# Fused attention kernel: the last residual add moved from VectorE to an accumulating DMA

## What was changed

Before, SP loads a block of x into the buffer `resid` ahead of the product, DVE adds each product from its PSUM bank to it, and SP stores the buffer. After, ACT copies each product into `resid`; then GpSimd issues a DMA that reads x from memory and adds it to what the buffer holds; then SP stores it. In a steady block ACT copies after its exponentials of tiles 29, 30 and 31 (two after the last), GpSimd issues the DMA after its second tile of the next block, and SP stores at the head of that next block's list. PE's third and fourth product come one tile earlier.

```diff
@@ SP
-            def load_resid(b2, j, lane, had):
-                sp.wait_ge(lane.out_stored, 16 * had + FIRST)
-                src = x_view[ds(b2, 1), :, :, block_cols(j)].rearrange("a p k n -> (a p) k n")
-                sp.dma_start(lane.resid[:, :, :], src).then_inc(lane.resid_loaded, 16)
...
-            def store_out(b2, j, lane=lanes[0]):
-                sp.wait_ge(resid_added, KTILES * (b2 * BLOCKS + j + 1) + FIRST)
+            def store_out(b2, j, had, lane=lanes[0]):
+                sp.wait_ge(lane.resid_loaded, 16 * (had + 1))
                 dst = out_view[ds(b2, 1), :, :, block_cols(j)].rearrange("a p k n -> (a p) k n")
                 sp.dma_start(dst, lane.resid[:, :, :]).then_inc(lane.out_stored, 16)
@@ SP, attend
-                if side >= 2:
-                    load_resid(b - 2, j, lanes[0], counted((b - 2) * BLOCKS + j))
+                if side >= 2 and j > 0:
+                    store_out(b - 2, j - 1, (b - 2) * BLOCKS + j - 1)
                 load_side_mix(b, j, side)
...
-                if side >= 2:
-                    store_out(b - 2, j)
@@ GpSimd
+            def add_x(b2, j, n2, lane=lanes[0]):
+
+                pool.wait_ge(resid_copied, KTILES * (n2 + 1) + FIRST)
+                src = x_view[b2:b2 + 1, :, :, block_cols(j)].rearrange("a p k n -> (a p) k n")
+                nc.gpsimd.dma_start(lane.resid[:, :, :], src, accum_op=ALU.add).then_inc(lane.resid_loaded, 16)
+
             def attend(b, j, parity, side, first=False, last=False):
                 n = b * BLOCKS + j
                 for t in range(KEYTILES):
                     split_probs(b, j, t)
+                    if side >= 2 and t == POOL_X and j > 0:
+                        add_x(b - 2, j - 1, n - 1 - 2 * BLOCKS)
...
             def tail(pair, concept):
+                for lane, j, n1, n2, had1, had2 in tail_blocks(pair, concept):
+                    add_x(BATCH - 2 if concept else BATCH - 1, j, n2, lane)
@@ ScalarE
+            def output_step(k, n2, had, lane=lanes[0], banks=side_bank):
+                if k == 0:
+                    act.wait_ge(lane.out_stored, 16 * had + FIRST)
+                act.wait_ge(resid_ready, KTILES * n2 + k + 1)
+                nc.scalar.activation(lane.resid[:, k, :], banks[1 - k % 2][:, :], ACT.Copy).then_inc(resid_copied, 1)
...
+                    if side >= 2 and t in ACT_OUTPUT:
+                        for k in ACT_OUTPUT[t]:
+                            output_step(k, n - 2 * BLOCKS, n - 2 * BLOCKS)
@@ VectorE
-            def output_step(k, n2, had, lane=lanes[0], banks=side_bank):
-                if k == 0:
-                    dve.wait_ge(lane.resid_loaded, 16 * (had + 1))
-                dve.wait_ge(resid_ready, KTILES * n2 + k + 1)
-                nc.vector.tensor_tensor(lane.resid[:, k, :], lane.resid[:, k, :], banks[1 - k % 2][:, :],
-                                        ALU.add).then_inc(resid_added, 1)
@@ tables
-PE_OUTPUT = {26: 0, 27: 1, 29: 2, 30: 3}
-DVE_OUTPUT = {27: 0, 29: 1, 30: 2, 31: 3}
+PE_OUTPUT = {26: 0, 27: 1, 28: 2, 29: 3}
+ACT_OUTPUT = {29: (0,), 30: (1,), 31: (2, 3)}
+POOL_X = 1
```

More of the change, by code:

```diff
@@ L170, in attention_kernel @@
         mix_high, mix_low = sem("mix_high"), sem("mix_low")
-        resid_ready, resid_added = sem("resid_ready"), sem("resid_added")
+        resid_ready, resid_copied = sem("resid_ready"), sem("resid_copied")
         raw = lambda ap: ap.bitcast(fp32)
@@ L313, in load_side_lat @@
                     if side >= 2:
-                        sp.wait_ge(resid_added, added)
+                        sp.wait_ge(resid_copied, added)
                     load_parts(lat_load, b - 1, j, side_split, lanes[0].lat_loaded)
@@ L367, in batch @@
                 store_lat(b, BLOCKS - 1)
+                if side >= 2:
+                    store_out(b - 2, BLOCKS - 1, (b - 1) * BLOCKS - 1)
             for u in range(XSLOTS):
@@ L387, in tail_loads @@
                         load_parts(lat_load, BATCH - 1, j, lane.lat_split, lane.lat_loaded)
-                    sp.wait_ge(resid_added, KTILES * (n2 - j % 2) + FIRST)
+                    sp.wait_ge(resid_copied, KTILES * (n2 - j % 2) + FIRST)
                     load_parts(mix_load, BATCH - 2 if concept else BATCH - 1, j, lane.mix_split, lane.mix_loaded)
@@ L392, in _ @@
             sp.wait_ge(lanes[0].mix_stored, 32 * BLOCKS * (BATCH - 1) + FIRST)
-            sp.wait_ge(resid_added, KTILES * BLOCKS * (BATCH - 2) + FIRST)
+            sp.wait_ge(resid_copied, KTILES * BLOCKS * (BATCH - 2) + FIRST)
             for concept in (True, False):
@@ L397, in _ @@
                 for pair in range(PAIRS):
-                    for lane, j, n1, n2, had1, had2 in tail_blocks(pair, concept):
-                        load_resid(b2, j, lane, had2)
                     if pair < PAIRS - 1:
@@ L402, in _ @@
                     for lane, j, n1, n2, had1, had2 in tail_blocks(pair, concept):
-                        store_out(b2, j, lane)
+                        store_out(b2, j, had2, lane)
                     if concept:
@@ L424, in project @@
                     lat_low_step(b - 1, BLOCKS - 1)
+                    if b > 2:
+                        add_x(b - 3, BLOCKS - 1, (b - 2) * BLOCKS - 1)
                 if has_next(b, j):
@@ L463, in _, with finish @@
             split_x(0, 0)
-            schedule(project, attend, lambda b: lat_low_step(b, BLOCKS - 1), tail)
+            def finish(b):
+                lat_low_step(b, BLOCKS - 1)
+                add_x(b - 2, BLOCKS - 1, (b - 1) * BLOCKS - 1)
+            schedule(project, attend, finish, tail)
         @block.scalar
@@ L586, in concept_steps, with output_steps @@
                         concept_step(step, n1, had1, lane, tail_banks[i])
+                def output_steps(i):
+                    lane, j, n1, n2, had1, had2 = blocks[i]
+                    for k in range(KTILES):
+                        output_step(k, n2, had2, lane, tail_out_banks[i])
                 if concept:
-                    for step in ("enc", "shift", "probs", "sums"):
+                    concept_steps("enc")
+                output_steps(0)
+                if concept:
+                    concept_steps("shift")
+                output_steps(1)
+                if concept:
+                    for step in ("probs", "sums"):
                         concept_steps(step)
@@ L623, in _ @@
             released = (lat_ready, lat_stored, clat_ready, lanes[0].mix_stored, lanes[0].out_stored, lat_low, mix_low,
-                        resid_added, sums_copied, sums_turned, low_ready, values_ready)
+                        resid_copied, sums_copied, sums_turned, low_ready, values_ready)
             released += (lanes[1].mix_stored, lanes[1].out_stored)
@@ L789, in attend @@
                         concept_step(DVE_CONCEPT[t], n - BLOCKS, j)
-                    if side >= 2 and t in DVE_OUTPUT:
-                        output_step(DVE_OUTPUT[t], n - 2 * BLOCKS, n - 2 * BLOCKS)
             def tail(pair, concept):
@@ L802, in tail @@
                     concept_steps("max")
-                for i, (lane, j, n1, n2, had1, had2) in enumerate(blocks):
-                    for k in range(KTILES):
-                        output_step(k, n2, had2, lane, tail_out_banks[i])
                 if concept:
@@ L971, in output_step @@
                 if k >= 2:
-                    pe.wait_ge(resid_added, KTILES * n2 + k - 1 + FIRST)
+                    pe.wait_ge(resid_copied, KTILES * n2 + k - 1 + FIRST)
                 mm(banks[1 - k % 2][:, :], w_ot_high[:, k * PART:(k + 1) * PART], mix_split[:, :],
@@ L1026, in attend @@
                         if side >= 2 and PE_TURN[t] == 0:
-                            pe.wait_ge(resid_added, KTILES * (kb - 2 * BLOCKS) + FIRST)
+                            pe.wait_ge(resid_copied, KTILES * (kb - 2 * BLOCKS) + FIRST)
                         turn(b, j - 1, PE_TURN[t])
@@ L1043, in finish @@
                 if not isinstance(b, int) or b > 1:
-                    pe.wait_ge(resid_added, KTILES * BLOCKS * (b - 1) + FIRST)
+                    pe.wait_ge(resid_copied, KTILES * BLOCKS * (b - 1) + FIRST)
                 for s in range(SUBS):
@@ L1059, in output_steps @@
                         output_step(k, n2, had2, lane.mix_split, lane, tail_out_banks[i])
-                pe.wait_ge(resid_added, KTILES * blocks[0][3] + FIRST)
+                pe.wait_ge(resid_copied, KTILES * blocks[0][3] + FIRST)
                 if concept:
```

## The program it belongs to

```python
# x: (8, 512, 64, 64) fp32; L = 64, HW = 4096; concepts: (256, 64)
def conv1x1(x, w):
    gain = 1.0 / np.sqrt(w.shape[1])
    return jnp.einsum('bchw,oc->bohw', x, w * gain)

def casual_attention(q, k, v):
    score = jax.nn.softmax(jnp.einsum('bcn,bcm->bnm', q, k), axis=-1)
    return jnp.einsum('bnm,bcm->bnc', score, v)

th, ph, g = (conv1x1(x, w).reshape(B, L, HW) for w in (w_theta, w_phi, w_g))
lat = casual_attention(th, ph, g).reshape(B, L, H, W)
sa_out = gamma_sa * conv1x1(lat, w_o) + x
enc = conv1x1(sa_out, w_theta).reshape(B, L, HW)
phi_c = broadcast(concepts.T)                       # (B, L, 256)
lat2 = casual_attention(enc, phi_c, phi_c).reshape(B, L, H, W)
out = gamma_moca * conv1x1(lat2, w_o) + sa_out
```

## Where the time went without the edit

| | |
|---|---|
| time, median of 3 runs | 3832.22 us (3829.38 to 3833.48) |
| profiled execution | 3824.95 us, span of the trace 3823.2 us |
| PE busy | 3534.7 us (92%) |
| DVE busy | 3175.5 us (83%) |
| POOL busy | 2869.2 us (75%) |
| ACT busy | 2790.2 us (73%) |
| chain that ended last | PE 47%, DVE 26%, issue 14%, POOL 5%, ACT 4%, DMA 3% |
| output adds of DVE (L767) | 192 beside the attention, 130.5 us in all; 32 more in the final part |
| load of x for the output, SP | 56 times 1024 KB, 5.7 us to landing |
| store of the output, SP | 56 times 1024 KB, 4.9 us to landing |

### One profiled run, no edit

One profiled execution on the slowest core, in us unless ns is written; L12 is line 12 of the kernel. 1 busy time (PEld: TensorE's weight loads), 2 busy tenths in 40 slices (PEclk: granted clock), 3 DMA queues, 4 the chain that ended last, 5 costly groups with the idle time before them and its releaser, 6 DMA issues.

```text
span 3823.2 us, 51772 instructions
## 1 busy us (share of the span) xinstructions
PE 3534.7 (92%) x15304; PEld 2593.3 (68%) x15304; DVE 3175.5 (83%) x5295; ACT 2790.2 (73%) x5185; POOL 2869.2 (75%) x2244
## 2 busy tenths in 40 slices
PE   6999999999999989999899999999999998999963
PEld 5666666666677767776677767777767776777632
DVE  6999688995899869997799968999689986999742
ACT  5777777876777868777677777877777786787720
POOL 2989768885788848888488876888678884888800
PEclk9999999999999999999999999999999999999976
DMA  4000120002222241222322222222422223122266
GB/s 129 6 12 15 45 67 23 23 20 81 77 72 72 67 124 46 68 72 77 119 72 72 70 87 86 66 70 69 123 76 72 72 67 102 50 67 70 80 217 225
DMA packets 267978, 289.63 MB, mean 76 GB/s; under 512 B 144048, under 2 KB 144560, under 8 KB 267696
## 3 DMA queue, kind: packets, MB, share of 16 engines
q1 hardware_dynamic: 267696, 286.31, 24.7%
HBM read 168.82 MB, written 100.66 MB: 70 GB/s over the span
## 4 chain that ended last, share of the span: by engine, by line
PE 47%; DVE 26%; issue 14%; POOL 5%; ACT 4%; DMA 3%; SPq 1%; ACTq 0%; POOLq 0%; DVEq 0%
DVE total_bank L725 14%; PE score_bank L904 6%; PE sum_bank L1023 6%; PE score_bank L906 6%; PE sum_bank L1017 6%; DVE tile_max L673 5%; POOL probs_low L435 5%; PE max_bank L839 5%; PE score_bank L869 4%; PE side_bank L869 3%; PE side_bank L958 3%; DVE total_bank L719 3%; DVE crow_max L748 2%; ACT probs_high L535 1%; ACT probs L532 1%
## 5 line engine op out<-in xcount | busy, mean ns | idle before, releaser
L435 POOL TENSOR_TENSOR probs_low<-probs,probs_high 128x512 fp32r<-128x512 f32 x2048 | 2628.2, 1308 | 374.7 <-PE sum_bank L1023 260.0
L532 ACT ACTIVATE probs<-score_bank 128x512 f32<-128x512 f32 x2048 | 1234.9, 603 | 528.8 <-PE score_bank L906 373.4
L673 DVE TENSOR_REDUCE tile_max<-max_bank 128x1 f32<-128x512 f32 x1920 | 1291.9, 683 | 200.5 <-PE max_bank L839 173.7
L725 DVE TENSOR_TENSOR total_bank<-total_bank,probs 128x512 f32<-128x512 f32 x1856 | 1281.5, 690 | 75.8 <-ACT probs L532 49.8
L535 ACT ACTIVATE probs_high<-score_bank 128x512 fp32r<-128x512 f32 x2048 | 1232.6, 602 | 0.0
L1023 PE MATMUL sum_bank<-probs_low,values 128*128 128x512 f32 x2048 | 852.4, 416 | 27.8 <-POOL probs_low L435 18.3
L904 PE MATMUL score_bank<-queries,keys_high 128*128 128x512 f32 x2048 | 844.2, 412 | 18.5 <-ACT probs_high L535 6.4
L839 PE MATMUL max_bank<-keys_high,search_q 128*128 128x512 f32 x1792 | 791.7, 442 | 55.5 <-DVE tile_max L673 54.6
L1017 PE MATMUL sum_bank<-probs_high,values 128*128 128x512 f32 x2048 | 816.4, 399 | 1.9 <-ACT sums_t L507 1.8
L906 PE MATMUL score_bank<-queries_shift,keys_low 128*128 128x512 f32 x2048 | 813.7, 397 | 0.0
L1023 PEld LDWEIGHTS sum_bank<-probs_low,values 128*128 128x128 f32 x2048 | 384.5, 188 | 253.0 <-POOL probs_low L435 184.0
(11 more groups left out here) (158 smaller groups left out, 3326.4 us busy)
## 6 DMA issues: line engine op xcount, KB each, us to landing
x_in<-in_x SPq DMA_DIRECT2D x64, 1024.0 KB, 5.7
resid<-in_x SPq DMA_DIRECT2D x56, 1024.0 KB, 5.7
out<-resid SPq DMA_DIRECT2D x56, 1024.0 KB, 4.9
search_q<-queries SPq DMA_DIRECT2D x64, 256.0 KB, 2.7
lat_scratch<-parts SPq DMA_DIRECT2D x128, 128.0 KB, 2.6
side_split<-lat_scratch SPq DMA_DIRECT2D x120, 128.0 KB, 3.0
mix_scratch<-parts SPq DMA_DIRECT2D x120, 128.0 KB, 2.7
side_split<-mix_scratch SPq DMA_DIRECT2D x96, 128.0 KB, 3.0
```

The source lines that it names most:

```text
L435: nc.gpsimd.tensor_tensor(probs_low[:, t % NL, :], probs[:, t % NE, :], raw(probs_high[:, t % NE, :]), ALU.subtract).then_inc(probs_low_re ...
L532: nc.scalar.activation(probs[:, t % NE, :], score_bank[t % 2][:, :], ACT.Exp).then_inc(probs_ready, 1)
L673: nc.vector.reduce_max(out, searched[:, :], AX.X).then_inc(max_taken, 1)
L725: nc.vector.tensor_tensor(total[:, :] if t == KEYTILES - 1 else total_bank[:, :], total_bank[:, :], probs[:, t % NE, :], ALU.add).then_inc ...
```

## A guess before measuring

No engine has much room, PE least; the block's end and next start count. ACT's copies 42 to 50 us, GpSimd's DMA 8 to 42 and the ends some 10 add 60 to 102 us: 3905 us, range 3850 to 3960.

## Measured

The kernel now needs 7.3% more time.

The kernel after takes 4112.03 us (4099.25 to 4116.67) against 3830.8 us before (3824.89 to 3833.48): a ratio of 1.0731, with a 95% interval of 1.0704 to 1.0759. It is 281 us slower; the range that was predicted ended at 3960.

A forecast was written before the change was run, and what follows sets the result against it.

The forecast's parts named there:

- the price of GpSimd's DMA: Accumulating DMA issued after GpSimd's second tile: 0.4 to 2 us an issue, half hidden behind ACT's lateness, 8 to 42 us.
- The clock: The prediction names no clock; it worked from a mid-batch 50 us stretch with PE busy 49.07.
- ACT's copies: Block's end: four copies, 2.0 to 2.4 us; 1.0 to 1.2 come through to PE, 42 to 50 us over 42 blocks.
- DVE's adds: Block's last tiles: removing 2.8 us of adds gains almost nothing; opposing case 1 us a block, 3790 us; faster 0.14.
- The final part: With the batches' last blocks, some 10 us more: DVE's 65.8 us waits go, but the megabyte lies between product and store.

## Looking back

### Why the prediction was wrong

The direction was right and the size was not: 3905 us were forecast, with 3960 as the upper end, and 4112 were measured.

**The step that failed: the price of GpSimd's DMA.** It was priced as time of GpSimd alone, 0.4 to 2 us an issue, half of it hidden, 8 to 42 us in all. As time of GpSimd the issue was well inside that (1.27 us); with the issue moved to tile 5, away from the add that it disturbs, what this issue costs the repeated blocks is about 15 us (2682.9 us from the first to the last output operation, against 2668.2 with SyncE moving x). That this lies within the 8 to 42 us is luck: a steady block, from DVE's first add to the next block's, took 49.65 and 49.64 us, so nothing of an issue came through there, and the 15 us lie at the ends of the batches. The loss came from a neighbour. At tile 1 of each block DVE adds the first two tiles of probabilities, both from SBUF; this add took 1.58 us before and, in 35 of the 36 blocks in which it met the issue, 3.83 to 3.97 us. In one of these blocks ACT waited 3.42 us for the buffer it reads, PE ran dry, and for the next 6.6 us PE's granted clock was 0.50 (1.2 GHz). The step failed because the issue was priced by what GpSimd loses and not by what it does to the engine beside it. From the first to the last output operation, GpSimd's accumulating DMA in place of a plain one of SyncE cost 2861.3 - 2668.2 = 193 us; a plain one of GpSimd cost 140 of them (2808.2 us).

**The main cause of the measured 281 us** is this one meeting of two engines: GpSimd's DMA issue beside DVE's first add, worth 174 to 178 us. Either half of it, removed alone, took this much back between the first and the last output operation: with the issue at tile 5 these were 2682.9 us instead of 2861.3 and the kernel took 3934.0 us; with the issue left at tile 1, but the first add split so that one operand lies in PSUM, they were 2687.4 us and the kernel took 3916.5 us (25 us of its gain lie before the first output, where nothing is issued). In the changed kernel itself, the one block in which the add got through beside the issue in 0.69 us took 49.8 us, the block before it 54.6. With a plain DMA from GpSimd the add still took 3.35 us and the kernel 4028.9; with the megabyte moved by SyncE at about the same moment the add took 1.58 us. So it is GpSimd's issue beside the add, not the bytes and not mainly the accumulation. Whether the issue itself holds the add, or the differences that GpSimd starts right behind it, was not separated: the add also took 2.93 or 2.94 us in 7 of the 16 blocks of batches 0 and 1, beside differences alone.

A page of the Trainium skill, "SBUF — State Buffer" (section "Who interferes with whom"), says that a DVE instruction with two inputs in SBUF contends with a GpSimd instruction that reads SBUF. The trace agrees for GpSimd's differences, which read SBUF: beside them the add with two SBUF operands took 1.58 us, where adds with one operand in PSUM took 0.69. By a rule of the same page of the Trainium skill (section "Summary: rules for kernel authors") the one that starts second is blocked until the first has finished. The rows show longer waits, and they decide: beside the issue to the end of the second difference behind it (3.84 us), and in batches 0 and 1, without an issue, up to the end of a second difference as well (2.94 us).

**The clock.** The prediction kept PE at the full clock of the stretch it was worked out from. The add is 3.84 - 1.58 = 2.26 us longer, which in 35 blocks is 79 us; moving the issue away from it gave back 178. The half clock after each stall fits the rest: between the first and the last output operation there were 321 us at half clock, and 85 with the issue at tile 5. PE did 19 matmuls in 6.6 us at half clock and 32 in the next 6.5, so 236 us more at half clock cost some 96 us by an estimate from these counts. That gives 175 of the 178; no run held the clock fixed, so the split is an estimate.

**ACT's copies: right in mechanism, and near in size.** It was said that of 2.0 to 2.4 us of copies 1.0 to 1.2 would come through at the block's end, 42 to 50 us in all. In the trace ACT's exponential ends 0.05 us before the score matmul that waits for it, where there had been 1.2 us of slack. With the copies left on ACT and x moved by SyncE a steady block took 49.64 us against 48.77 before, 0.87 us more, and the kernel 3888.6 us. All the blocks together took 59.4 us longer: 37 by this, and 23 at the ends of the batches, which had been put into a term of some 10 us.

**DVE's adds: nothing seen of a gain.** The prediction credited the removal of 2.8 us of DVE work a block with almost nothing, because DVE's next add waits for maxima that wait for PE. In the kernel with SyncE moving x, which has that removal and no disturbance by GpSimd, the time was 62 us above the kernel before. The removal was not run without ACT's copies, so a gain hidden in their price isn't excluded.

**The final part: too low.** It was put at some 10 us together with the last blocks of the batches. From the last output operation beside the attention to the end there were 196.3 us before and 226.7 after, 30 us more. With the accumulating DMA at tile 5, and with the first add split, it was 224.3 and 225.6; with a plain DMA from GpSimd 193.1, and with SyncE 198.0. So the 30 us belong to the accumulation, whose megabyte took 8.5 us to land over the run as a whole, against 6.1 for a plain one from GpSimd.

The whole, by spans (286.0 us): GpSimd's accumulating DMA in the blocks 193.1 (174 to 178 by its meeting with the add), what is left of the change there with SyncE moving x 59.4 (ACT's copies and the ends of the batches), the final part 30.4, the start 3.1.

### What to carry to other kernels

Before a DMA is given to GpSimd, look at which DVE instruction stands beside its issue: here the choice of tile, or of an operand's memory, was worth 174 to 178 us in the blocks, and the issue's own 1.27 us some 15. Free time of an engine doesn't show what its work does to a neighbour; a group of one line whose mean differs from that of its siblings (1.58 against 0.69 us for the same sum before the change) is the sign that two engines already meet there. And where PE has no slack, price a stall at its length and the slower clock behind it.

### What the runs showed that was not expected

- Beside a DMA issue by GpSimd of 1.25 us a DVE add with two SBUF operands was held for longer than the issue lasts: 3.84 us, against 1.58 in the kernel before and 0.69 with one operand in PSUM. One such add ended at 1751.35, 0.57 us after the second of the differences that followed the issue. Why it didn't get in between the two was not tried.
- It is a close race, and not only the issue's doing. In 7 of the 16 blocks of batches 0 and 1 the add took 2.93 or 2.94 us with no issue (in the kernel before in 5 of the 16), and in one of 36 blocks it took 0.69 us beside one.
- Adding as the data lands changes the price of the DMA at both ends: the issue took 1.27 us against 0.77 for a plain one from GpSimd, and the landing 8.5 us against 6.1; SyncE's plain load of the same megabyte, at about the same moment, landed after 5.8 us.
- PE fell to half its clock for 6.6 us although it was busy 47.16 of the 50 us around it: a stretch of 4 us in which it was busy for 2.08 went ahead of the fall.
